# Register loads of the experts without comparisons, and the last stage's elementwise work spread over three engines

**Profiler page.** How to read it: one execution, slowest core, us unless ns; L and a number is a source line. 1 busy time by engine, 2 the same in 40 slices (tenths; PEclk the granted TensorE clock), 3 DMA queues, 4 the chain that set the end, 5 groups by cost and what they waited for, 6 DMA issues and landing times. The chain is left out here.

```text
span 3477.6 us, 78732 instructions
## 1 busy us (share of the span) xinstructions
PE 2825.9 (81%) x25545; PEld 1843.3 (53%) x25546; DVE 1967.5 (57%) x5006; ACT 1595.3 (46%) x4199; POOL 1087.7 (31%) x1909
## 2 busy tenths in 40 slices
PE   6999899899899821698999859888888888888646
PEld 3665566566566611465666435555556555555422
DVE  4666666666666657322222345666666666666497
ACT  4555455454455422433333344555554554555233
POOL 3333333333333300122222233333333333333212
PEclk9999999999999955799999779999999999999765
DMA  2000000000000053200000420000000000000201
GB/s 73 16 20 13 14 19 13 14 20 13 13 19 15 5 169 110 66 30 26 28 28 29 149 88 15 15 14 19 13 13 15 19 13 13 15 18 9 68 0 38
DMA packets 80236, 111.71 MB, mean 32 GB/s; under 512 B 9066, under 2 KB 66362, under 8 KB 79626
## 3 DMA queue, kind: packets, MB, share of 16 engines
q1 hardware_dynamic: 74666, 95.48, 8.8%
q0 software_dynamic: 5472, 14.95, 1.4%
HBM read 86.54 MB, written 23.86 MB: 32 GB/s over the span
## 5 line engine op out<-in xcount | busy, mean ns | idle before, releaser
L326 POOL TENSOR_SCALAR att_probs<-att_probs,att_rinv 100x361 f32<-100x361 f32 x1024 | 577.1, 576 | 1350.2 <-DVE att_rinv L532 1347.1
L538 DVE COPY att_pt<-att_ptps 128x300 f32<-128x300 f32 x1024 | 433.1, 464 | 335.6 <-PE att_ptps L697 334.6
L432 ACT ACTIVATE att_probs<-att_masked,att_negmax 100x361 f32<-100x361 f32 x512 | 301.5, 590 | 473.0 <-DVE att_negmax L524 470.9
L432 ACT ACTIVATE att_probs<-att_score,att_negmax 100x361 f32<-100x361 f32 x512 | 283.1, 558 | 393.6 <-DVE att_negmax L527 393.6
L524 DVE CUSTOM_DVE_ANT_0 att_masked<-att_score,att_maskb 100x361 f32<-100x361 f32 x512 | 252.7, 532 | 252.1 <-PE att_score L688 249.0
L715 PE MATMUL att_av<-att_pt,att_v 128*64 128x100 f32 (+1 forms) x6144 | 379.1, 258 | 3.0 <-DVE att_pt L538 2.8
L527 DVE TENSOR_REDUCE att_negmax<-att_score 100x2 f32<-100x722 f32 x256 | 231.8, 906 | 227.3 <-PE att_score L688 227.3
L648 PE MATMUL att_ring<-att_c_hi,att_wkv_hi 128*128 128x361 f16 x512 | 170.6, 333 | 230.1 <-DVE att_k_lo L508 204.3
L697 PE MATMUL att_ptps<-att_ident,att_probs 100*128 100x100 f32 x3072 | 353.0, 250 | 3.2 <-POOL att_probs L326 2.6
L715 PEld LDWEIGHTS att_av<-att_pt,att_v 128*64 128x64 f32 (+1 forms) x6144 | 278.6, 137 | 142.6 <-issue 136.6
L697 PEld LDWEIGHTS att_ptps<-att_ident,att_probs 100*128 100x128 f32 x3072 | 310.4, 141 | 54.2 <-POOL att_probs L326 6.2
(11 more groups left out here) (280 smaller groups left out, 6746.5 us busy)
## 6 DMA issues: line engine op xcount, KB each, us to landing
route_w_stage<-in_moe_w SPq DMA_DIRECT2D x64, 316.0 KB, 3.4
att_c_main<-in_ctx_main SPq DMA_DIRECT2D x64, 180.5 KB, 2.6
att_c_rem<-in_ctx_rem SPq DMA_DIRECT2D x64, 180.5 KB, 2.6
rows<-att_out SPq DMA_DIRECT2D x64, 100.0 KB
sum_y<-moe_y SPq DMA_DIRECT2D x10, 640.0 KB, 9.6
att_x<-in_x SPq DMA_DIRECT2D x32, 100.0 KB
route_x<-rows SPq DMA_DIRECT2D x5, 640.0 KB, 5.6
moe_xn<-route_xn SPq DMA_DIRECT2D x5, 640.0 KB, 3.8
```

The source lines that it names most:

```text
L326: nc.gpsimd.tensor_scalar(probs[:, h % 4, 0:KEYS], probs[:, h % 4, 0:KEYS], rinv[:, h:h + 1], 1.0, ALU.mult, ALU.mult).then_inc(norm_done, 1)
L432: nc.scalar.activation(probs[:, h % 4, 0:KEYS], src, ACT.Exp, scale=sign, bias=negmax[:, h:h + 1], accum_out=rowsum[:, h:h + 1]).then_inc( ...
L538: nc.vector.tensor_copy(pt_sb[:, h % PT_RING, :], pt_ps[h % 2][:, 0:KEY_TILES * SEQ]).then_inc(pt_done, 1)
```

**Timings so far.**

| stretch of the span | us | PE busy | DVE busy | ACT busy | POOL busy | granted clock |
|---|---|---|---|---|---|---|
| experts, 1500 to 1564.6 | 64.6 | 64.60 | 21.18 | 28.33 | 18.01 | 1.00 |
| register reload, 1564.6 to 1572.3 | 7.7 | 0.42 | 0.00 | 0.38 | 0.99 | 0.74 |
| just after it, 1572.3 to 1580 | 7.7 | 7.70 | 2.06 | 2.49 | 1.38 | 0.82 |
| hidden units, 3355 to 3405 | 50.0 | 36.99 | 48.01 | 23.92 | 0.00 | 0.96 |
| down product, 3414 to 3478 | 64.0 | 39.27 | 49.15 | 23.39 | 18.15 | 0.50 |

**Task.**

```python
x = x + xattn0(layernorm(x), ctx)
x = x + moe(layernorm(x))      # 8 experts, the best 2 per token
x = x + xattn1(layernorm(x), ctx, mask)
x = x + ffn(layernorm(x))      # shown below

def act_quant(v, clip):        # one scale for the whole tensor
    s = sigmoid(clip) * max(abs(v)) / 127
    return clip_(round(v / s), -128, 127) * s
def weight_quant(w):           # one scale per row
    s = max(abs(w), axis=1) / 127
    return clip_(round(w / s), -128, 127) * s
def ffn(y):                    # 3200 tokens, 256 -> 704 -> 256
    yq = act_quant(y, clip_x)
    h = silu(yq @ weight_quant(w_gate).T) * (yq @ weight_quant(w_up).T)
    return act_quant(h, clip_down) @ weight_quant(w_down).T
```

**Modification.** The register loads lose the comparison of each loaded value with its limits. In the hidden units every odd unit's up bank is copied and scaled to SBUF by ScalarE and its product taken by GpSimd; VectorE takes each unit's largest value one unit later, and Silu's ring has four buffers instead of two. In the down product ScalarE rounds (into a ring of four), VectorE clips, GpSimd subtracts the constant, and VectorE adds the rows.

```diff
 def entries(table, b, n, limit):
     return nc.values_load_multi_w_load_instructions(table[0:1, bass.ds(b, n)], engines=[pe.engine],
-                                                    min_val=0, max_val=limit)[1]
+                                                    min_val=0, max_val=limit,
+                                                    skip_runtime_bounds_check_because="a count of seven comparisons times a fixed stride")[1]
...
+        def on_pool(k):
+            return k % 2 == 1
...
# gpsimd
-                def add_rows(k):
-                    pool.wait_ge(o_mul, k + 1)
-                    nc.gpsimd.tensor_tensor(out_sb[:, k % 2, :], out_sb[:, k % 2, :], x_sb[:, k, :], ALU.add).then_inc(o_done, 1)
+                for k, (f, c) in enumerate(UNITS):
+                    if on_pool(k):
+                        pool.wait_ge(silu_done, k + 1)
+                        pool.wait_ge(up_done, pool_units(k))
+                        nc.gpsimd.tensor_tensor(h_sb[0:rows, f, at:at + cols], silu_sb[0:rows, k % SILU_RING, 0:cols], up_sb[0:rows, k // 2 % 2, 0:cols],
+                                                ALU.mult).then_inc(pool_hid, 1)
                 for k in range(TILES):
-                    add_rows(k)
+                    pool.wait_ge(hq_ready, k + 1)
+                    if k >= 2:
+                        pool.wait_ge(o_full, k - 1)
+                    for lo, hi, rows in Q_PARTS:
+                        last = nc.gpsimd.tensor_scalar(hq16[0:rows, k % 2, lo:hi, :], hq[0:rows, k % HQ_RING, lo:hi, :], -ROUND, 1.0,
+                                                       ALU.add, ALU.mult)
+                    last.then_inc(hq16_ready, 1)
# scalar, behind each Silu
+                    if on_pool(k):
+                        if k >= 4:
+                            wait_product(act, k - 4)
+                        nc.scalar.activation(up_sb[0:rows, k // 2 % 2, 0:cols], up_ps[k % 2][0:rows, 0:cols], ACT.Copy,
+                                             scale=w_act[0:rows, Q_TILES + f:Q_TILES + f + 1]).then_inc(up_done, 1)
# scalar, down product
-                        last = nc.scalar.activation(hq16[0:rows, k % 2, lo:hi, :], hq[0:rows, k % 2, lo:hi, :], ACT.Copy, bias=-ROUND)
-                    last.then_inc(hq16_ready, 1)
+                        last = nc.scalar.activation(hq[0:rows, k % HQ_RING, lo:hi, :], h_sb[0:rows, lo:hi, P * k:P * (k + 1)], ACT.Copy,
+                                                    scale=inv[0:rows, 1:2], bias=ROUND)
+                    last.then_inc(hq_rounded, 1)
# vector, down product: clips tile k, adds the rows of k - 3, combines k - 2
-                        last = nc.vector.tensor_scalar(hq[0:rows, k % 2, lo:hi, :], h_sb[0:rows, lo:hi, P * k:P * (k + 1)],
-                                                       inv[0:rows, 1:2], ROUND, ALU.mult, ALU.add)
...
-                    if k >= 1:
-                        combine(k - 1)
+                    if k >= 3:
+                        add_rows(k - 3)
+                    if k >= 2:
+                        combine(k - 2)
# tensor, hidden units
                     if k >= 2:
-                        pe.wait_ge(hid_done, k - 1)
+                        if on_pool(k - 2):
+                            pe.wait_ge(up_done, pool_units(k - 2))
+                        else:
+                            pe.wait_ge(hid_done, k - 1 - pool_units(k - 2))
```

More of the change, by code:

```diff
@@ L1640 @@
 QCOLS = 512
+HQ_RING = 4
+SILU_RING = 4
 Q_CHUNKS = [(at, min(QCOLS, TOKENS - at)) for at in range(0, TOKENS, QCOLS)]
@@ L1675, in mlp_phase @@
         down_row = sb("down_row", [P, DIM], F32)
-        silu_sb = sb("silu", [P, 2, QCOLS], F32)
-        hq = sb("hq", [P, 2, Q_TILES, P], F32)
+        silu_sb, up_sb = sb("silu", [P, SILU_RING, QCOLS], F32), sb("up", [P, 2, QCOLS], F32)
+        hq = sb("hq", [P, HQ_RING, Q_TILES, P], F32)
         hq16 = sb("hq16", [P, 2, Q_TILES, P], F16)
@@ L1706, in mlp_phase @@
         t_full, t_done, yt_done, row_full = sem("t_full"), sem("t_done"), sem("yt_done"), sem("row_full")
-        scales_ready = sem("scales_ready")
+        scales_ready, up_done, pool_hid = sem("scales_ready"), sem("up_done"), sem("pool_hid")
         gu_full, silu_done, hid_done = sem("gu_full"), sem("silu_done"), sem("hid_done")
@@ L1716, in mlp_phase, with pool_units, wait_product @@
         Q_PARTS = ((0, Q_TILES - 1, P), (Q_TILES - 1, Q_TILES, Q_LAST))
+        def on_pool(k):
+            return k % 2 == 1
+        def pool_units(k):
+            return sum(on_pool(i) for i in range(k + 1))
+        def wait_product(eng, k):
+            if on_pool(k):
+                eng.wait_ge(pool_hid, pool_units(k))
+            else:
+                eng.wait_ge(hid_done, k + 1 - pool_units(k))
         def tile_rows(f):
@@ L1760, in _, with largest_of_all @@
                 nc.gpsimd.tensor_scalar(w_q[:, 0, :, :].rearrange("p f d -> p (f d)"), gate, -ROUND, 1.0, ALU.add, ALU.mult).then_inc(wq_ready, 1)
-                for k in range(2):
+                def largest_of_all(k):
                     pool.wait_ge(part_ready, k + 1)
                     nc.gpsimd.partition_all_reduce(amax[:, k:k + 1], part[:, k:k + 1], P, bass.bass_isa.ReduceOp.max).then_inc(amax_ready, 1)
-                def add_rows(k):
-                    pool.wait_ge(o_mul, k + 1)
-                    nc.gpsimd.tensor_tensor(out_sb[:, k % 2, :], out_sb[:, k % 2, :], x_sb[:, k, :], ALU.add).then_inc(o_done, 1)
-                for k in range(TILES):
-                    add_rows(k)
+                largest_of_all(0)
+                for k, (f, c) in enumerate(UNITS):
+                    rows, (at, cols) = tile_rows(f), Q_CHUNKS[c]
+                    if on_pool(k):
[3 more added lines that the diff above has]
+                                                ALU.mult).then_inc(pool_hid, 1)
+                largest_of_all(1)
+                for k in range(TILES):
+                    pool.wait_ge(hq_ready, k + 1)
[5 more added lines that the diff above has]
+                    last.then_inc(hq16_ready, 1)
             @block.scalar
@@ L1791, in _ @@
                     act.wait_ge(gu_full, k + 1)
-                    if k >= 2:
-                        act.wait_ge(hid_done, k - 1)
-                    nc.scalar.activation(silu_sb[0:rows, k % 2, 0:cols], gate_ps[k % 2][0:rows, 0:cols], ACT.Silu,
+                    if k >= SILU_RING:
+                        wait_product(act, k - SILU_RING)
+                    nc.scalar.activation(silu_sb[0:rows, k % SILU_RING, 0:cols], gate_ps[k % 2][0:rows, 0:cols], ACT.Silu,
                                          scale=w_act[0:rows, f:f + 1]).then_inc(silu_done, 1)
+                    if on_pool(k):
+                        if k >= 4:
+                            wait_product(act, k - 4)
+                        nc.scalar.activation(up_sb[0:rows, k // 2 % 2, 0:cols], up_ps[k % 2][0:rows, 0:cols], ACT.Copy,
+                                             scale=w_act[0:rows, Q_TILES + f:Q_TILES + f + 1]).then_inc(up_done, 1)
+                act.wait_ge(scales_ready, 2)
                 for k in range(TILES):
-                    act.wait_ge(hq_ready, k + 1)
-                    if k >= 2:
-                        act.wait_ge(o_full, k - 1)
+                    if k >= HQ_RING:
+                        act.wait_ge(hq16_ready, k - HQ_RING + 1)
                     for lo, hi, rows in Q_PARTS:
-                        last = nc.scalar.activation(hq16[0:rows, k % 2, lo:hi, :], hq[0:rows, k % 2, lo:hi, :], ACT.Copy, bias=-ROUND)
-                    last.then_inc(hq16_ready, 1)
+                        last = nc.scalar.activation(hq[0:rows, k % HQ_RING, lo:hi, :], h_sb[0:rows, lo:hi, P * k:P * (k + 1)], ACT.Copy,
+                                                    scale=inv[0:rows, 1:2], bias=ROUND)
+                    last.then_inc(hq_rounded, 1)
             @block.vector
@@ L1874, in _, with largest @@
                 dve.wait_ge(q_ready, GROUPS)
+                step(nc.vector.memset(hmaxes[:, :], 0.0))
+                def largest(k):
+                    f, c = UNITS[k]
+                    rows, (at, cols) = tile_rows(f), Q_CHUNKS[c]
+                    wait_product(dve, k)
+                    return nc.vector.tensor_reduce(hmaxes[0:rows, k:k + 1], h_sb[0:rows, f, at:at + cols], AX.X, ALU.max,
+                                                   apply_absolute_value=True)
                 for k, (f, c) in enumerate(UNITS):
                     rows, (at, cols) = tile_rows(f), Q_CHUNKS[c]
[L1879 to L1888, removed]
+                    if not on_pool(k):
+                        dve.wait_ge(silu_done, k + 1)
+                        nc.vector.scalar_tensor_tensor(h_sb[0:rows, f, at:at + cols], up_ps[k % 2][0:rows, 0:cols],
+                                                       w_act[0:rows, Q_TILES + f:Q_TILES + f + 1], silu_sb[0:rows, k % SILU_RING, 0:cols],
```

(25 more changed lines are left out.)

**After the run.** The kernel now needs 1.6% less time.

The changed kernel took 3422.12 us (median of four runs, 3416.89 to 3425.26 us) against 3477.07 us for the kernel before on the same chip: a ratio of 0.9842, 95% interval 0.9825 to 0.9859, 55 us less. The profiled execution took 3416.89 us, its span is 3415.1 us.

The account below looks back on a forecast made before the run. Bounds: TensorE's register reloads in the experts, VectorE and a bank loop in the hidden units, VectorE in the down product. Minus 39, 1 and 14 us sum to 54; 51 us were taken off: 3426 us, range 3411 to 3442 us.

Parts of the forecast that it names:

- Experts: TensorE's register reloads: seventeen comparisons, some 5 us of a 7.28 us gap, go; with 3 us of clock, minus 39 us.
- the forecast's strongest counter-argument: Experts' register loads: comparisons only fill time the loads need anyway; with a slow GpSimd subtraction 3483 us, chance of slower 0.02.
- The clock's share of it: Experts, matmuls behind each reload gap: lower clock for a few matmuls, partly kept after about 2 us gaps; 3 us gained.
- Hidden units: Half of VectorE's products leave, but a nearly as long loop stays for the even units: 0 to 2 us, taken as minus 1.
- a loop of 2.65 to 2.76 us: Hidden units: matmuls 1.02, Silu 0.69, product 0.74 us and handovers through two banks, per two units, against 2.76 us now.
- Down product: Last stage: a tile falls from 2.35 to 1.75 us, 25 times 0.6 is 15 us less; with head and tail minus 14.
- the binding loop: Down product, out's two buffers: addition, store of 1.96 us, combine, clip, addition; about 3.5 us per two tiles.
- the feared 2.6 us: Down product: GpSimd's subtraction for a tile, held up by VectorE's traffic; part of the slower case, 3483 us, chance 0.02.
- The 1,536-column row: Profile row of GpSimd whose slope gave its down-product subtraction 0.8 us for 640 columns, 1.2 us with the short part.

**Why the prediction was right.**

The forecast was 3426 us, 51 us less; 3422.12 us were measured, 55 us less.

- **Experts, forecast minus 39 us, measured minus 42.** This is the main cause of the outcome: TensorE's sequencer compared each of seventeen loaded values per eight blocks with its limits, some 0.3 us each, while its queue of matmuls was empty and the other engines had next to nothing to do. With the comparisons left out of the kernel before and nothing else changed, it took 3432.73 us against 3474.93, 42.2 us of the 55; with the comparisons put back into the changed kernel it took 3461.86 us, and only 13.1 us were left. TensorE's waits at the reloads fell from 55.5 to 19.6 us. Leaving out nine of the seventeen put the gaps at 4.4 us between 7.1 and 2.1, so it is the comparisons' own time, one after the other, and not the wait for the table: the forecast's strongest counter-argument, that they only filled time which the loads need anyway, is refuted.
- **The clock's share of it, forecast 3 us, measured some 6.** The forecast let a gap of about 2 us keep some of the lower clock that follows a gap. That held: of the six inner gaps of the changed kernel, one was followed by a drop (granted clock 0.98 over the next eight blocks, 68.3 us of matmuls), while the stretches behind the others stood at 1.00, the upper level of 2.4 GHz (66.6 us for eight blocks). The same matmuls took 485.0 and 487.0 us in the two traces with all comparisons and 478.8 to 481.2 us in the three without. The mechanism was right and the term about half of what was measured. A shorter gap isn't sure to give it: with gaps of 4.4 us the matmuls took 489.0 us in the one trace there is.
- **Hidden units, forecast minus 1 us, measured minus 1.4 us by the period.** Taking half of the products off VectorE, which was busy all the time, moved a pair of units from 2.76 to 2.68 us, for 18 full pairs. The forecast had the reason: matmuls, Silu and product through one pair of banks are a loop of 2.65 to 2.76 us whoever takes the other product. The relief of the busiest engine went into waits: 18.9 us for Silu in front of its products instead of 5.9. The gain is read from the periods alone: the whole phase, from its first matmul to the start of the last maximum, took 59.0 and 57.2 us in two traces of the old code and 57.4, 57.0 and 55.5 us in three of the new. The loop too is read from the chain; no run with a third pair of banks tested it.
- **Down product, forecast minus 14 us, measured minus 11.7.** From the start of the last maximum over the units to the end it took 68.5 us before (3409.15 to 3477.6) and 56.8 us after (3358.33 to 3415.1); two more traces of the changed code have 57.6 and 59.1 us, so the gain is 9 to 12 us. The forecast named the binding loop rightly (addition, store, combine, clip), but at 1.75 us a tile; it is 1.60, mainly because a store is over in 1.70 us on the chain and not in the 1.96 us that stood behind the last one. This too is read from the chain; no run gave the output more buffers. GpSimd's subtraction took the 1.2 us a tile of the forecast (0.81 us for 640 columns and 0.42 us for the short part), so the feared 2.6 us did not come. The 1,536-column row alone would have given 0.61 us for 640 columns in proportion; the slope needs a second row as well.
- **What the forecast missed** works the other way: GpSimd changes its configuration between its maximum over the partitions and its ordinary operations. Before, both maxima stood next to each other and both changes fell into stretches in which GpSimd waited anyway. Now a change stands before the second maximum, 5.3 us on the path, and one behind it, which by the trace (read, not tested) holds up the first subtraction by some 2 us: the first tile's clipping starts at 3368.0 us and lasts 0.6 us, and GpSimd begins at 3370.93 us. With VectorE taking the products of the last twelve units, GpSimd's last product was over 12 us ahead of the maximum's input, the 5.3 us were 0.1, and the phase took 178.8 us instead of 182.9. The Trainium skill's GPSIMD Engine Reference, section Instruction dispatch, says that the first call of a freshly loaded kernel on GpSimd pays about 6 us, 5.95 in its measurement. The trace is near it, with 5.6 us from the configuration's row at 3358.2 us to the operation's start at 3363.81 us; the change back took longer, 6.8 us. What GpSimd does in that time no run here shows.
- **How near the total came is partly luck.** The forecast's terms add up to 54 us, and it took 51 without a reason for the difference. The experts gave 3 us more than their term and the down product 2 to 5 us less; within the down product a faster loop and the missed changes of configuration work against each other.

**What to carry to other kernels.**

Look at the gaps of the busiest engine that are put down to "issue" and list the sequencer's own instructions in them: seventeen cheap-looking comparisons of values read at run time cost 5 us per reload here, the time of some thirty matmuls (0.17 us each), because nothing was queued behind them. Before work is taken off an engine that is busy all the time, add up the loop through the buffers that tie it to its neighbours; where that loop is nearly as long as the engine's work, the relief buys little more than the difference (here 0.08 us per pair of units). And when GpSimd gets ordinary work between two of its special operations, look for the change of configuration in its queue, and place its last ordinary instruction far enough ahead of the special one (here the change took 5.6 us, and 12 us were enough).

**What the runs showed of the hardware that was not expected.**

- A comparison with its assert shows as 146 and 18 ns on TensorE's queue, but occupies it for 0.28 to 0.32 us: nine lie between 1564.75 and 1567.6 us in the trace of before, eight between 1569.67 and 1571.9 us. Summing the rows' durations would have given little more than half.
- GpSimd's change of configuration started as soon as the work ahead of it was done, and did not wait for the input of the operation behind it: in the run with the early last product, which ended at 3348.6 us, it started at 3348.9 us, 12 us before that input. The rows themselves last 4 to 83 ns; the 5.6 to 7.3 us show only as idle time in front of the next instruction.
- The time that TensorE spent at the lower clock level (matmuls 0.34 us apart instead of 0.17) did not grow with the gap before it in the three places read. After the 7.28 us gap at 1572.29 us it lasted until about 1575.0 us; after one of 4.42 us, in the run with eight comparisons left, from 1565.07 to about 1571 us. After the one 2.11 us gap of the changed kernel that did cost clock, the matmuls resumed at full speed and slowed down 1.4 us later, from 1559.0 to about 1562.5 us. In the three traces without comparisons such a drop followed 3 of the 18 inner gaps of 1.9 to 2.2 us, one in each trace.
